# Householder tridiagonalization: sums of x and u against A u taken directly, the next column as r minus omega p, norm work ahead of the wait for A x

**Profile.** One profiled execution on the slowest core, in us unless ns is written; L12 is line 12 of the kernel. 1 busy time (PEld: TensorE's weight loads), 2 busy tenths in 40 slices (PEclk: granted clock), 3 DMA queues, 4 the chain that ended last, 5 costly groups with the idle time before them and its releaser, 6 DMA issues. The chain is left out here.

```text
span 3253.6 us, 40850 instructions
## 1 busy us (share of the span) xinstructions
PE 1931.9 (59%) x8496; PEld 1684.1 (52%) x8496; DVE 2272.8 (70%) x13811; ACT 794.6 (24%) x2948; POOL 255.3 (8%) x367
## 2 busy tenths in 40 slices
PE   6777877778555555551000004057697788788777
PEld 6777777777444444441000003046476676677666
DVE  6666766667888787778999999967544544554553
ACT  1111111111111111112000001025344344344434
POOL 0000000000000000003222223001100000000000
PEclk9999999999999999997555556578898888888888
DMA  0000000000000000001000000002000000000000
GB/s 23 1 1 1 1 1 1 1 1 0 1 1 1 1 1 1 1 1 43 0 1 0 1 1 1 1 20 64 26 7 6 13 13 0 13 13 0 13 6 7
DMA packets 23030, 22.99 MB, mean 7 GB/s; under 512 B 1584, under 2 KB 19664, under 8 KB 22736
## 3 DMA queue, kind: packets, MB, share of 16 engines
q1 hardware_dynamic: 20304, 13.15, 1.4%
q0 software_dynamic: 2560, 8.39, 0.8%
HBM read 13.15 MB, written 8.39 MB: 7 GB/s over the span
## 5 line engine op out<-in xcount | busy, mean ns | idle before, releaser
L297 PE MATMUL bank<-R,A 128*128 128x2 f32 x1280 | 308.7, 352 | 0.0
L297 PEld LDWEIGHTS bank<-R,A 128*128 128x128 f32 x1280 | 303.7, 333 | 0.0
L303 PE MATMUL bank<-Qp,const 128*128 128x4 f32 x768 | 205.2, 361 | 164.8 <-DVE Qp L404 164.8
L303 PEld LDWEIGHTS bank<-Qp,const 128*128 128x128 f32 x768 | 182.8, 318 | 186.9 <-DVE Qp L404 186.9
L667 DVE SCALAR_TENSOR_TENSOR q<-rec,nb,q 128x14 f32<-128x14 f32 (+1 forms) x1270 | 277.2, 257 | 0.0
L331 ACT ACTIVATE nrm<-nx,tiny 128x1 f32<-128x1 f32 x256 | 75.4, 294 | 756.7 <-DVE nx L381 756.7
L663 DVE RECIPROCAL rec<-q 128x14 f32<-128x14 f32 (+1 forms) x1270 | 247.9, 237 | 11.8 <-DVE q L667 1.4
L1399 ACT ACTIVATE gate<-bank,gbias 128x128 f32<-128x128 f32 (+3 forms) x576 | 208.8, 432 | 174.9 <-PE bank L1354 137.2
L286 PE MATMUL bank<-R 128*128 128x10 f32 (+15 forms) x768 | 204.1, 374 | 61.7 <-DVE R L366 58.9
L286 PEld LDWEIGHTS bank<-R 128*128 128x128 f32 x768 | 183.0, 319 | 86.8 <-issue 83.9
L774 PE MATMUL bank<-tq,const 128*128 128x1 f32 x2 | 0.6, 361 | 367.1 <-DVEq L854 367.1
(11 more groups left out here) (363 smaller groups left out, 4612.3 us busy)
## 6 DMA issues: line engine op xcount, KB each, us to landing
xnext<-in_x SPq DMA_DIRECT2D x16, 256.0 KB, 3.4
x_scratch<-x1out POOLq DMA_DIRECT2D x16, 256.0 KB, 3.6
xin<-x_scratch SPq DMA_DIRECT2D x16, 256.0 KB, 2.8
out<-yout POOLq DMA_DIRECT2D x16, 256.0 KB, 2.7
const<-in_consts SPq DMA_DIRECT2D x1, 1495.5 KB, 6.3
adjN<-in_adj SPq DMA_DIRECT2D x1, 256.0 KB, 6.5
wqkv<-in_L_gnn_Wqkv SPq DMA_DIRECT2D x1, 192.0 KB, 7.8
W<-in_L_gnn_W SPq DMA_DIRECT2D x2, 64.0 KB, 3.5
```

Source lines behind the costliest of these rows:

```text
L297: last = mm(pZ[:, u, :], A[:, t, u * P:(u + 1) * P], R[:, t, 0:XE], start=(t == tiles[0]), stop=(t == tiles[-1]))
L303: last = mm(pG[:, :], ones, Qp[:, t, :, :].rearrange("p a b -> p (a b)"), start=(t == tiles[0]), stop=(t == tiles[-1]))
```

**Timings so far.**

| what | value |
|---|---|
| median of three runs | 3256.26 us (3255.88 to 3257.19) |
| the profiled execution's own time | 3255.26 us |
| its span | 3253.6 us |
| busy: PE, DVE, ACT, POOL | 1931.9, 2272.8, 794.6, 255.3 us |
| two-tile stretch / lone stretch | 22 to 814 us / 814 to 1468 us |

**Computes.**

```python
deg = jnp.sum(A, axis=0) + jnp.sum(A, axis=1) - jnp.diagonal(A)
d_inv_sqrt = jnp.where(deg > 0, jax.lax.rsqrt(deg), 0.0)
L = jnp.diag(deg) - A
L_norm = d_inv_sqrt[:, None] * L * d_inv_sqrt[None, :]
_, U = jnp.linalg.eigh(L_norm)
agg = jnp.einsum('mn,bnd->bmd', U.T, features)
h = jax.nn.relu(agg @ W1 + b1)
out = h @ W2 + b2
return jnp.einsum('nm,bmd->bnd', U, out)
```

**Patch.** It replaces and reorders the work of a step around A x:

- u = x + tau e is formed before A x is there (tau has the sign opposite to sigma's), with the squares, the root and beta; x0 comes out of the same ones-matmul as the norm (`xx` now holds x times (x, e)).
- A u = A x + tau A e is formed first, and PE sums only x and u against it (`Qp` of 2 columns per tile in place of 4); where there are two tiles, both lie side by side in one matmul and DVE adds them (`gsum`).
- The next column is r - omega p minus a multiple of u, with omega = tau + x0; the multiple's factor `bR` and `uA` are made ahead. `xm`, `xmA`, `crd`, `rc`, `v1`, `uAu` go.
- The next step's `xx` comes directly behind `x` and `k2`, ahead of `Pe`. In the lone phase PE takes the squares before the dots; in the two-tile phase the dots come first.
- ACT takes `half_n2`; the next unit column waits for A x; in the two-tile phase it comes last.

The core of the diff (the same number of leading blanks is taken off each line; renames XE to PC and declarations left out):

```diff
...
+        def x_dots():
+            pe.wait_ge(h_x, k + 1)
+            if j:
+                for t in tiles:
+                    last = mm(dots[:, 0, 0:at], R[:, t, XC:EC].broadcast_to([P, P]), R[:, t, lead:PC + w],
+                              start=(t == tiles[0]), stop=(t == tiles[-1]))
+                last.then_inc(h_D, 1)
+
+        def squares():
+            pe.wait_ge(h_xx, k + 1)
+            mm(pS[:, own], ones, xx[:, own], start=True, stop=True).then_inc(h_s, 1)
...
-        pe.wait_ge(h_x, k + 1)
-        for t in tiles:
-            last = mm(dots[:, 0, 0:XE + w], R[:, t, 0:1].broadcast_to([P, P]), R[:, t, 0:XE + w],
-                      start=(t == tiles[0]), stop=(t == tiles[-1]))
-        last.then_inc(h_D, 1)
-        pe.wait_ge(h_xx, k + 1)
-        mm(pN2[:, 0:len(tiles)], ones, xx[:, tiles[0]:T2], start=True, stop=True).then_inc(h_s, 1)
+        if lone:
+            squares()
+            x_dots()
+        else:
+            x_dots()
+            squares()
...
-        for t in tiles:
-            last = mm(pG[:, :], ones, Qp[:, t, :, :].rearrange("p a b -> p (a b)"),
-                      start=(t == tiles[0]), stop=(t == tiles[-1]))
-        last.then_inc(h_g, 1)
+        mm(pG[:, own], ones, Qp[:, own], start=True, stop=True).then_inc(h_g, 1)
...
+        u_col = R[:, here, PC + 2 * j + 1:PC + 2 * j + 2]
         act.wait_ge(h_n2, k + 1)
         A_(nrm[:, :], n2, ACT.Sqrt, bias=tiny[:, :]).then_inc(h_nrm, 1)
+        A_(half_n2[:, :], n2, ACT.Copy, scale=0.5).then_inc(h_half, 1)
+
+        def next_unit():
+            act.wait_ge(h_z, k + 1)
+            A_(R[:, here, EC:PC], unit[:, here, bass.ds(k + 2, 1)], ACT.Copy).then_inc(h_e, 1)
         act.wait_ge(h_u, k + 1)
-        A_(R[:, here, 1:2], unit[:, here, bass.ds(k + 2, 1)], ACT.Copy).then_inc(h_e, 1)
-        A_(V[:, here, bass.ds(k, 1)], R[:, here, XE + 2 * j + 1:XE + 2 * j + 2], ACT.Copy)
-        A_(Pe[:, here, 2 * j:2 * j + 1], R[:, here, XE + 2 * j + 1:XE + 2 * j + 2], ACT.Copy).then_inc(h_pe, 1)
+        if lone:
+            next_unit()
         act.wait_ge(h_b, k + 1)
+        A_(nbeta[:, :], beta, ACT.Copy, scale=-1.0).then_inc(h_nb, 1)
         A_(kept[:, bass.ds(k, 1), :], stat[:, :].unsqueeze(1), ACT.Copy)
-        A_(nbeta[:, :], beta, ACT.Copy, scale=-1.0).then_inc(h_nb, 1)
+        A_(V[:, here, bass.ds(k, 1)], u_col, ACT.Copy)
+        A_(Pe[:, here, 2 * j:2 * j + 1], u_col, ACT.Copy).then_inc(h_pe, 1)
+        if not lone:
+            next_unit()
...
-        dve.wait_ge(h_x, k + 1)
-        v.tensor_tensor(xx[:, here], x, x, ALU.mult).then_inc(h_xx, 1)
-        below_h = later[:, here, bass.ds(k + 1, 1)].rearrange("p t o -> p (t o)")
-        i_xm = ch.mark(v.tensor_tensor(xm[:, here], x, below_h, ALU.mult))
-        dve.wait_ge(h_D, k + 1)
-        i_x0 = ch.mark(v.tensor_copy(x0, dots[:, 0, 1:XE]))
-        if j:
+        def correction():
             dve.wait_ge(h_pe, k)
             dve.wait_ge(h_w, k)
-            i_E = ch.mark(v.tensor_tensor(Ec[:, here, :, 0:w], Pe[:, here, 0:w].unsqueeze(2).broadcast_to([P, nt, 2, w]),
-                                          dots[:, 0:2, XE:XE + w].unsqueeze(1).broadcast_to([P, nt, 2, w]), ALU.mult))
+            dve.wait_ge(h_D, blk * (PANEL - 1) + (first // PANEL * (PANEL - 1) + j))
+            return ch.mark(v.tensor_tensor(Ec[:, here, :, 0:w], Pe[:, here, 0:w].unsqueeze(2).broadcast_to([P, nt, 2, w]),
+                                           dots[:, 0:2, at - w:at].unsqueeze(1).broadcast_to([P, nt, 2, w]), ALU.mult))
+
+        if j and not lone:
+            i_E = correction()
         dve.wait_ge(h_s, k + 1)
-        v.tensor_reduce(n2, pN2[:, 0:nt], AX.X, ALU.add).then_inc(h_n2, 1)
-        ch.reach(i_x0)
-        i_sgn = ch.mark(v.tensor_scalar(sgn[:, :], x0, 0.0, 0.5, ALU.is_lt, ALU.subtract))
+        v.tensor_reduce(nx[:, :], pS[:, own].rearrange(by_sum, c=2), AX.X, ALU.add).then_inc(h_n2, 1)
+        if j and lone:
+            i_E = correction()
         dve.wait_ge(h_n2, k + 1)
-        i_half = ch.mark(v.tensor_scalar(half_n2[:, :], n2, 0.5, None, ALU.mult))
+        i_sgn = ch.mark(v.tensor_scalar(sgn[:, :], x0, 0.0, 0.5, ALU.is_ge, ALU.subtract))
...
-        dve.wait_ge(h_z, k + 1)
-        if j:
-            ch.reach(i_C)
-            i_zr = ch.mark(v.tensor_tensor(zr[:, here, :], pZ[:, here, :], Cc[:, here, :], ALU.subtract))
-        else:
-            i_zr = ch.mark(v.tensor_copy(zr[:, here, :], pZ[:, here, :]))
-        ch.reach(i_n2s)
         ch.reach(i_nrms)
-        i_sig = ch.mark(scaled(sigma, n2s[:, :], inv[:, :], nrms[:, :]))
-        ch.reach(i_zr)
-        v.tensor_tensor(Qp[:, here, :, :], R[:, here, 0:XE].unsqueeze(3).broadcast_to([P, nt, 2, 2]),
-                        zr[:, here, :].unsqueeze(2).broadcast_to([P, nt, 2, 2]), ALU.mult).then_inc(h_q, 1)
-        ch.reach(i_sig)
-        i_hh1 = ch.mark(v.scalar_tensor_tensor(hh1[:, :], sigma, 0.5, x0, ALU.mult, ALU.subtract))
-        dve.wait_ge(h_q, k + 1)
-        scaled(u, e, sigma, x, ALU.subtract).then_inc(h_u, 1)
-        ch.reach(i_half)
+        i_tau = ch.mark(scaled(tau, n2s[:, :], inv[:, :], nrms[:, :]))
+
+        def Ax():
+            dve.wait_ge(h_z, k + 1)
+            if j:
+                ch.reach(i_C)
+                return ch.mark(v.tensor_tensor(zr[:, here, :], pZ[:, here, XC:PC], Cc[:, here, :], ALU.subtract))
+            return ch.mark(v.tensor_copy(zr[:, here, :], pZ[:, here, XC:PC]))
+
+        if lone:
+            i_zr = Ax()
+        ch.reach(i_tau)
+        scaled(u, e, tau, x).then_inc(h_u, 1)
+        i_hh1 = ch.mark(v.scalar_tensor_tensor(hh1[:, :], tau, 0.5, x0, ALU.mult, ALU.add))
+        i_om = ch.mark(v.tensor_tensor(om[:, :], tau, x0, ALU.add))
+        if lone:
+            ch.reach(i_zr)
+            i_Au = ch.mark(scaled(Au[:, here], r, tau, z))
+        i_rtau = ch.mark(v.reciprocal(rtau[:, :], tau))
         ch.reach(i_hh1)
-        i_hh = ch.mark(v.scalar_tensor_tensor(hh[:, :], hh1[:, :], sigma, half_n2[:, :], ALU.mult, ALU.add))
-        i_crd = ch.mark(v.tensor_scalar(crd[:, :], half_n2[:, :], 0.0, -1.0, ALU.is_le, ALU.mult))
-        i_rsig = ch.mark(v.reciprocal(rsig[:, :], sigma))
-        ch.reach(i_hh)
-        v.reciprocal(beta, hh[:, :]).then_inc(h_b, 1)
-        i_Au = ch.mark(scaled(Au[:, here], r, sigma, z, ALU.subtract))
-        ch.reach(i_crd)
-        i_rc = ch.mark(v.tensor_scalar(rc[:, here], r, crd[:, :], None, ALU.mult))
-        dve.wait_ge(h_b, k + 1)
-        i_xmA = ch.mark(v.tensor_scalar(xmA[:, here], xm[:, here], beta, rsig[:, :], ALU.mult, ALU.mult))
+        dve.wait_ge(h_half, k + 1)
+        i_hh = ch.mark(scaled(hh[:, :], hh1[:, :], tau, half_n2[:, :]))
+        if not lone:
+            ch.reach(i_hh)
+            v.reciprocal(beta, hh[:, :]).then_inc(h_b, 1)
+            dve.wait_ge(h_b, k + 1)
+            ch.reach(i_rtau)
+            i_bR = ch.mark(v.tensor_tensor(bR[:, :], beta, rtau[:, :], ALU.mult))
+            ch.reach(i_bR)
+            dve.wait_ge(h_u, k + 1)
+            i_uA = ch.mark(v.scalar_tensor_tensor(uA[:, here], u, bR[:, :], below_h, ALU.mult, ALU.mult))
+            i_zr = Ax()
+            ch.reach(i_zr)
+            i_Au = ch.mark(scaled(Au[:, here], r, tau, z))
         ch.reach(i_Au)
+        dve.wait_ge(h_u, k + 1)
+        v.tensor_tensor(q_by_tile, R[:, here, XC:PC + w + 2:PC + w + 1 - XC],
+                        Au[:, here].unsqueeze(2).broadcast_to([P, nt, 2]), ALU.mult).then_inc(h_q, 1)
+        if lone:
+            ch.reach(i_hh)
+            v.reciprocal(beta, hh[:, :]).then_inc(h_b, 1)
+            dve.wait_ge(h_b, k + 1)
+            ch.reach(i_rtau)
+            i_bR = ch.mark(v.tensor_tensor(bR[:, :], beta, rtau[:, :], ALU.mult))
         v.tensor_scalar(p, Au[:, here], beta, None, ALU.mult).then_inc(h_p, 1)
-        ch.reach(i_rc)
-        i_zz = ch.mark(scaled(zz[:, here], z, rsig[:, :], rc[:, here]))
-        ch.reach(i_zz)
+        if lone:
+            ch.reach(i_bR)
+            i_uA = ch.mark(v.scalar_tensor_tensor(uA[:, here], u, bR[:, :], below_h, ALU.mult, ALU.mult))
+        dve.wait_ge(h_p, k + 1)
+        ch.reach(i_om)
+        ch.link(scaled(zz[:, here], p, om[:, :], r, ALU.subtract))
...
```

More of the change, by code:

```diff
@@ L242, in build @@
         stat = sb("stat", [P, 2])
-        sigma, beta = stat[:, 0:1], stat[:, 1:2]
+        tau, beta = stat[:, 0:1], stat[:, 1:2]
         nx = sb("nx", [P, 2])
-        xx = sb("xx", [P, T2])
+        n2, x0 = nx[:, 0:1], nx[:, 1:2]
+        gsum = sb("gsum", [P, 2])
         kept = sb("kept", [P, N, 2])
@@ L248, in build @@
         flip = sb("flip", [P, N])
-        half_n2, nrm, sgn, n2s, nrms, inv, hh1, hh, rsig, crd, xAu, v1, uAu, k2, nbeta = (sb(n, [P, 1]) for n in
-            ("half_n2", "nrm", "sgn", "n2s", "nrms", "inv", "hh1", "hh", "rsig", "crd", "xAu", "v1", "uAu", "k2", "nbeta"))
+        nrm, half_n2, sgn, n2s, nrms, inv, om, hh1, hh, rtau, bR, k2, nbeta = (sb(n, [P, 1]) for n in
```

(30 more changed lines are left out.)

72 lines of the change are left out of this document (44 added, 28 removed).

**Outcome.** Run time went down by 2.5%.

The changed kernel takes 3173.77 us (median of four runs, 3172.2 to 3173.85) against 3256.55 (3255.88 to 3257.19): ratio 0.9745, 95% interval 0.9728 to 0.9762, faster. The profiled execution took 3173.83, its span fell by 81.4 to 3172.2. The forecast was 3184, range 3143 to 3224.

What follows compares the result with a forecast made beforehand. Two-tile was taken as bound by DVE's tail plus PE, lone by DVE's order (`xx` behind `uAu`, `k2`, `Pe`). Gains of 26.4 two-tile and 45.6 lone make 72 us: 3256.26 - 72 = 3184, range 3143 to 3224.

Steps and rivals of the forecast that it cites:

- The bound, two-tile: Two-tile step after the change: DVE reaches `zr` at 5.61, 0.61 after A x is ready; the idle 0.96 goes.
- The two-tile period: Two-tile steady step, `zr` to `zr`: 5.75 before, 5.61 forecast, 0.14 less.
- 120 of them make 16.8: Two-tile steady periods: 0.14 less each, 16.8 us in all; longer unit dots in panels' last steps take 1.6 back.
- The boundary: Between panels: two-tile 1.40 less, times 8, 11.2 us; lone 1.00 less, seven times, and 0.2 at the end, 7.2 us.
- The lone period: Lone step, `nx` to `nx`: 4.47 against 4.77, 0.30 less, 112 times, 33.6 us; `Ec` and `Cc` near 0.18.
- Rule 3: Second wait as an instruction of its own: met costs about 0.01; unmet, the start comes 0.13 after the result's end.
- Rule 4: On PE, the same two cases of a wait of its own: 0.06 if met, about 0.16 if unmet.
- Unknown prices: DVE: strided PSUM pair 0.16 taken, other end 14 us more; waiting address instruction 0.13 taken, other end gives 20 us.
- A x sets the period: Rival, two-tile: `zr` starts at 5.04, 0.71 less, 120 times, 85 us in place of 16.8; time 3116; chance 0.08.
- The longer norm chain: Rival, two-tile: eight links each 0.03 to 0.04 later, period 5.9, 18 us lost; time 3219; chance 0.12.
- Waits paid one by one: Rival, DVE's queue: every wait of its own costs 0.09, met or not; slower, about 3365; chance 0.07.
- Nothing: Rival, both stretches: the norm chain takes back exactly what the earlier start of `x` gains; 3256; chance 0.03.

Runs made afterwards that it cites:

- the two tests above: Changed kernel, two-tile stretch: `zr` ahead of `bR`, `uA` behind `p`, 3105.79 us; or two spare matmuls between squares and A x, 3210.38 us.
- the run on `Ec`: Changed kernel, lone stretch: `Ec` moved from right behind `nx` to behind `n2s`, `Cc` to between `nrms` and `tau`; 3152.32 us, ratio 0.9684.
- two orders mended: Changed kernel with two-tile `zr` ahead of `bR` and `uA` behind `p`, and lone `Ec` behind `n2s`, `Cc` behind `nrms`; 3083.28 us, ratio 0.947.
- All four kernels: Kernel with both orders, waits exchanged at two or three places, three also with lone `uA` behind `zz`; 3060.07, 3043.81, 3053.25, 3052.70 us.

**Why the prediction was right, and where it was off.**

The forecast gain was 72 us, the span fell by 81.4: by the table above 4.6 of the difference lie in the two-tile periods, 4.8 in the lone ones, and the other terms cancel.

- **The bound, two-tile** ("the norm chain is late in place of A x"): shown by the two tests above. `x` at 1.50 was forecast to the hundredth, `nx` to `zr` 2.27 came as 2.26, A x ends 0.59 ahead of `zr` against 0.61.
- **The two-tile period**, 5.61, came as 5.57 in the typical step. In the mean over all 120 steps it is 5.61, but against 5.78 before, not the typical 5.75 that the forecast took. The term "120 of them make 16.8", less 1.6, was 19.8. It is a small difference of two large sums; `x` to `nx` was 1.82 for 1.84, and the last step of a panel paid 0.11 for its longer unit dots, not 0.20.
- **The boundary**, 1.40, measured 1.38 over seven two-tile ones; lone 0.91 for 1.00.
- **The lone period**, 4.47, holds only for wide `Ec`: 4.35 with few columns, 4.48 with many. One width, 0.18 for `Ec` and `Cc` in all steps, is the mis-sized part, 3 us net of a few longer steps per panel. Another 2 us come from the first step of a panel, which took 4.95 before, not 4.77, and now takes 4.11.
- **The reason for the lone gain** stood in the working: `nx` to `x` was to grow from 2.95 to 3.20 (3.24 came), `x` to `xx` to shrink from 0.99 to 0.33 (0.33 came). What the prediction did not draw from it is that the move alone gives more than the whole change there, and that most of the 0.29 by which `nx` to `x` grows is the price of an order, `Ec` ahead of the signed norm; the kernel before with `xx` moved and the run on `Ec` show that.
- **Rule 3** (a met wait apart 0.01, an unmet one 0.13 behind the end) held: 0.005 or less, and 0.10 to 0.14. **Rule 4** on PE held: 0.15 in the lone step above (`xx` ends at 988.30, the squares start at 988.45).
- **Unknown prices**: `nx` as a pair from PSUM is busy 0.16, the end that was taken; `uA` starts 0.14 behind the end of `bR`, 0.13 taken.
- **Rivals.** A x sets the period: refuted here, though with `zr` moved up it nearly does, at 5.02 for the 5.04 forecast. The longer norm chain: `nx` to `zr` is 2.26, and above 2.4 was to speak for it. Waits paid one by one: refuted. Nothing: refuted.

**What to carry to other kernels.**

When a change moves work ahead of a wait, only what the waiting instruction's successors need at once should go there: `bR` and `uA`, wanted only at `x`, 1.5 us later, cost 70 us by standing ahead of `zr`, and next to nothing in the gaps behind it. Before crediting an algebraic rewrite, try its cheapest part alone on the old kernel; here one moved instruction gave 71 of 83 us by the ratios. And before giving the rewrite up, look for what its order holds back: with two orders mended it is 99.5 us faster than the old kernel with that one move (3083.28 against 3182.79). Where an instruction has two waits, see that the one that is met last rides on it, and that what it computes stays the same.

**What was not expected.**

- Exchanging two waits ahead of a matmul made it start 0.06 instead of 0.15 behind its operand and, in the lone squares, changed the numbers. All four kernels that share the exchange ahead of the lone squares show this; it was not tried alone, and its cause stays open. An early start by itself does not do it: in the kernel before, whose numbers are the reference's, the lone squares also start 0.06 behind `xx`.
- In the changed kernel, at two steps of every two-tile panel, one instruction comes some 0.24 to 0.32 late though nothing that it needs has just ended: `zr` in the step above (0.24 idle, eight times, 1.9 us in the group's row), `x` three steps later. The lone panels have such steps too, and so has the kernel before; the places move from program to program. What it is was not tried.
